# A mixer's recurrence over chunks and its gate, moved from the front of a kernel into the calls of its transformer

## The chip, the cores and the metric

The program runs on the 8 cores of one Trainium2 chip. Each core takes 2 of the 16 sequences and works alone; nothing passes between cores. The metric is the device time of the slowest core in microseconds (us). The engines are TensorE (PE in the profile, PEld for its weight loads), VectorE (DVE), ScalarE (ACT), GpSimd (POOL) and the queue that issues the transfers (SP).

## The reference

Two modules read the same input of 16 sequences x 256 tokens x 128 channels, and their outputs are added to it at the end.

The **mixer** projects queries, keys and values, passes them through a causal convolution of 4 taps and a SiLU, and cuts them into 4 heads of 32. A delta rule runs over chunks of 32 tokens. Inside a chunk it needs the inverse of a lower triangle T, which gives u = T v and w = T kb. Over the 8 chunks a state S of 32 x 32 per head is carried:

```
u_i = ui - wi @ S
o_i = qi @ S + attn @ u_i
S   = S * lam + ki.T @ u_i
```

Four streams then stand for each token: a short filter of the values (3 taps), a long one (63 taps), the delta rule's output and the values themselves. A gate takes mean, variance, maximum and norm of each stream and head, joins them to the token's input, runs a layer with GELU and a layer to 16 logits, a softmax with a floor, and weighs the four streams. The mixture is normalised by its root mean square and projected.

The **transformer** has 6 layers of local attention (16 heads of 64, window 32 and the one before, queries and keys normalised and rotated), each followed by a feed-forward layer with a norm ahead and a GELU gate.

## The kernel before, in words

The program is three blocks in a row; within a block each engine has its own list of instructions, written out by hand, and semaphores join them. There is no planner: the order of a list is the order of execution on that engine.

**normalise_input** loads weights, normalises the input and turns it. **delta_mixer** is the front: convolutions as shifted products, products of keys with keys and queries, eight bands of the long filter (line 814, copied out by ScalarE, line 434), the inverse by steps on DVE (lines 581, 585; turned at 587 and 588), two corner products (line 861), the blocks for u and w (line 837), and then the recurrence: for each of 8 chunks TensorE multiplies w by the state (line 888), DVE subtracts (line 727), TensorE forms the update (line 896), DVE applies it (line 731). Between those steps DVE does the statistics (helper `beside_scan`: sums at line 606, maxima 610, scalings 618, centring 620, variances 634, short taps 651 and 654). After the last step come the statistics of the delta stream, the norms by a square root on ScalarE, the gate's first layer (line 904), its GELU, the logits (line 907). ScalarE converts the transformer's first weights to a high part (line 143) and POOL subtracts to get the low part (line 147) beside the recurrence.

**local_transformer** runs over 12 units, a unit being one sequence in one layer, two to a layer. `pipeline(body)` issues 13 calls; in call k, `x` is unit k and `y` is unit k-1, and each engine's `body` interleaves the front half of `x` with the back half of `y`. In a call TensorE projects queries and keys (line 1743: three products of high and low parts), DVE rotates (lines 1475, 1481), POOL adds and scales (lines 1115, 1125), TensorE turns (line 1782) and scores (line 1805), DVE takes maxima and sums (lines 1529, 1537), POOL divides (line 1134), TensorE turns the probabilities and weighs the values (line 1844). Then follow the output projection (line 1871), the norm, the feed-forward part (lines 1910, 1920) and the residual (line 1598). At each new unit the input is split into a high part on ScalarE and a low part on DVE (line 1461, `low_half`). Where a layer ends (odd units), the next layer's 6 weight pieces are converted: `next_weights` on ScalarE (high) and on DVE (low, line 147). Values go to DRAM and come back as windows; there are two sets of windows and of turned queries, used in turn.

Call 0 also holds the rest of the mixer: softmax and probabilities on DVE (lines 1628 to 1650), four weighings and two additions on POOL (lines 1153, 1161, 1164), the root mean square by eleven dependent steps on DVE (`newton_rsqrt`), and the projection on TensorE (line 1943). The mixer's arrays lie in the second set of windows, which POOL zeroes afterwards, in calls 1 and 2; it zeroes the keys in call 0.

## Time and profile before

| | us |
|---|---|
| median of 3 runs | 606.99 |
| lowest and highest of them | 604.09, 607.77 |
| profiled execution | 604.32 |
| its span, core 0, the slowest | 602.4 |
| its fastest core | 597.4 |
| PE, DVE, ACT, POOL busy | 511.7, 432.2, 383.7, 332.0 |

The span runs from the first to the last instruction of a core. The profile shows one execution. Busy time is the union of an engine's instructions; a busy TensorE is not TensorE at its peak, since matmuls overlap and their ends are modelled. PEclk is the clock that TensorE was granted, as a share of 2.4 GHz. In a timeline a row is a run of like instructions: start, length, engine, line, operation, output<-input, shape, count, and in brackets the idle time ahead of it and what ended that. One fp32 product of 512 columns shows as two records.

### The profile page before, as it was taken

How to read it: one execution, taken by the hardware profiler on the slowest of the kernel's cores; microseconds unless marked ns; L12 is line 12 of the kernel's file. 1: busy time of each engine (PE TensorE's matmuls, PEld its weight loads, DVE VectorE, ACT ScalarE, POOL GpSimd, SP SyncE). 2: the span in 40 equal slices, each digit the busy share in tenths (PEclk: the TensorE clock that was granted, in tenths of full speed). 3: DMA queues.
4: the chain of work that ended last, by engine and by line, in shares of the span. 5: the costliest groups of instructions: out<-in, count | busy, mean ns of one | idle time of the engine just before them, and what ended most of it. 6: DMA issues, size and time to landing. Idle time of an engine off the chain costs nothing.

```text
span 602.4 us, 16434 instructions; the slowest of 8 cores (597.4 to 602.4 us)
## 1 busy us (share of the span) xinstructions
PE 511.7 (85%) x6378; PEld 395.1 (66%) x6378; DVE 432.2 (72%) x959; ACT 383.7 (64%) x765; POOL 332.0 (55%) x306
## 2 busy tenths in 40 slices
PE   0878545689979999989998899988999989999975
PEld 0768432357757777767786677866768667777753
DVE  3295782887778777797677976879768797777512
ACT  2234332257777677876779667786687766876633
POOL 3161313785975646756458565675655756656400
PEclk9975555689999999999999999999999999999997
DMA  6813002532343543424623247142571331723400
GB/s 151 261 37 109 4 2 67 189 86 50 97 106 115 149 129 96 108 76 140 177 72 98 53 171 202 39 117 52 175 187 50 112 71 17 200 63 98 115 1 9
DMA packets 25372, 60.99 MB, mean 101 GB/s; under 512 B 3920, under 2 KB 7248, under 8 KB 24528
## 3 DMA queue, kind: packets, MB, share of 16 engines
q1 hardware_dynamic: 25296, 59.95, 35.7%
q8 instruction: 51, 0.84, 0.7%
q14 instruction: 25, 0.20, 0.1%
HBM read 47.09 MB, written 12.85 MB: 99 GB/s over the span
## 4 chain that ended last, share of the span: by engine, by line
PE 58%; DVE 10%; ACT 8%; issue 5%; POOL 2%; ACTq 0%; DVEq 0%; POOLq 0%
PE bank L1743 16%; PE bank L1844 7%; PE bank L1871 7%; PE bank L1782 5%; PE bank L1805 5%; PE bank L1861 4%; PE bank L1828 4%; PE bank L1910 3%; DVE w_lo L147 2%; PE bank L1815 2%; PE bank L1920 2%; PE bank L1800 1%; PE bank L1887 1%; PE bank L1896 1%; DVE xs_lo L1461 1%
## 5 line engine op out<-in xcount | busy, mean ns | idle before, releaser
L1115 POOL TENSOR_TENSOR qk<-rot_a,rot_b 128x512 f32<-128x512 f32 x96 | 125.3, 1305 | 34.2 <-PE bank L1782 21.4
L1125 POOL TENSOR_TENSOR qk<-qk,rn 128x512 f32<-128x512 f32 x96 | 99.7, 1048 | 51.1 <-DVE rn L1506 49.4
L1134 POOL TENSOR_TENSOR pr<-pr,prec 128x512 f32<-128x512 f32 x48 | 55.6, 1159 | 85.8 <-DVE prec L1540 85.8
L1743 PE MATMUL bank<-w_hi,xs_hi 128*128 128x512 f32 x144 | 68.8, 478 | 11.1 <-DVE xs_lo L1461 8.8
L1240 ACT ACTIVATE sq<-bank 128x512 f32<-128x512 f32 x96 | 57.4, 598 | 28.9 <-DVE rot_b L1481 27.8
L1475 DVE TENSOR_TENSOR rot_a<-bank,rot 128x512 f32<-128x512 f32 x96 | 65.9, 686 | 9.4 <-PE bank L1743 7.3
L1782 PE MATMUL bank<-ident,qk 128*128 128x128 f32 x384 | 59.3, 278 | 10.0 <-POOL qk L1125 5.6
L1489 DVE TENSOR_REDUCE ss<-sq 128x8 f32<-128x512 f32 x96 | 63.8, 678 | 4.2 <-ACT sq L1240 2.9
L1262 ACT ACTIVATE kT<-bank 64x512 f32<-64x512 f32 x96 | 56.6, 590 | 15.7 <-PE bank L1782 14.5
L1481 DVE TENSOR_TENSOR rot_b<-bank,rot 128x512 f32<-128x512 f32 x96 | 65.4, 681 | 0.0
L1782 PEld LDWEIGHTS bank<-ident,qk 128*128 128x128 f32 x384 | 46.9, 143 | 25.2 <-POOL qk L1125 14.1
L1743 PE MATMUL bank<-w_lo,xs_hi 128*128 128x512 f32 x144 | 59.3, 411 | 0.0
L1743 PE MATMUL bank<-w_hi,xs_lo 128*128 128x512 f32 x144 | 58.9, 409 | 0.0
L1805 PE MATMUL bank<-kT,qT 128*32 128x128 f32 x1536 | 51.9, 276 | 0.0
L1805 PEld LDWEIGHTS bank<-kT,qT 128*32 128x32 f32 x1536 | 39.0, 109 | 12.3 <-issue 12.3
L1529 DVE TENSOR_REDUCE negmax<-bank 128x8 fp32r<-128x512 f32 x48 | 33.0, 688 | 17.5 <-PE bank L1805 17.3
L1871 PE MATMUL bank<-oT,wb 128*128 128x256 f32 x192 | 43.5, 379 | 0.7 <-ACT oT L1308 0.7
L1299 ACT ACTIVATE o_tok<-bank 128x512 f32<-128x512 f32 x48 | 28.7, 598 | 24.0 <-PE bank L1844 24.0
L1910 PE MATMUL bank<-xn,wb 128*128 128x256 f32 x144 | 37.8, 402 | 6.1 <-ACT xn L1323 6.1
L1743 PEld LDWEIGHTS bank<-w_hi,xs_hi 128*128 128x128 f32 x144 | 28.3, 197 | 22.2 <-DVE xs_lo L1461 11.7
L1871 PEld LDWEIGHTS bank<-oT,wb 128*128 128x128 f32 x192 | 35.6, 190 | 7.0 <-ACT oT L1308 2.3
L1248 ACT ACTIVATE qT<-bank 128x512 f32<-128x512 f32 x36 | 21.3, 591 | 25.2 <-PE bank L1782 25.1
(227 smaller groups left out, 1070.7 us busy)
## 6 DMA issues: line engine op xcount, KB each, us to landing
value_scratch<-v SPq DMA_DIRECT2D x24, 512.0 KB, 2.8
stage<-in_wqkv SPq DMA_DIRECT2D x6, 1536.0 KB, 6.6
vw_first<-value_scratch SPq DMA_DIRECT2D x36, 256.0 KB, 4.7
vw_last<-value_scratch SPq DMA_DIRECT2D x36, 256.0 KB, 4.6
d_band<-in_band SPq DMA_DIRECT2D x8, 512.0 KB, 6.2
wb<-in_wb_all SPq DMA_DIRECT2D x6, 576.0 KB, 6.2
wb<-in_wb_all SPq DMA_DIRECT2D x6, 512.0 KB, 4.3
vw_first<-value_scratch SPq DMA_DIRECT2D x12, 192.0 KB, 3.7
```

The lines of the kernel that those rows point to most:

```text
L1115: nc.gpsimd.tensor_tensor(qk[:, c % QK_SLOTS, :], rot_a[:, c % 2, :], rot_b[:, c % 2, :], ALU.add)\
L1125: nc.gpsimd.tensor_tensor(y, y, rn[:, x.q, 8 * c:8 * c + 8].unsqueeze(2).to_broadcast([P, 8, DH]), ALU.mult).then_inc(S["scaled"], 1)
L1240: nc.scalar.activation(sq[:, c % 2, :], ps_proj[c % 2][:, :], ACT.Square).then_inc(S["squared"], 1)
L1262: nc.scalar.activation(kT[rows, 4 * grp:4 * grp + 4, r, WIN + half * P:WIN + (half + 1) * P], ps_turn[rows, :].rearrange("p (c t) -> p c t ...
L1475: nc.vector.tensor_tensor(rot_a[:, c % 2, :].rearrange("p (h d) -> p h d", h=8), ps_proj[c % 2][:, :].rearrange("p (h d) -> p h d", h=8), ...
L1481: nc.vector.tensor_tensor(rot_b[:, c % 2, :].rearrange("p (h a d) -> p h a d", h=8, a=2), swapped, sin, ALU.mult).then_inc(S["rotated"], 1)
L1489: nc.vector.tensor_reduce(ss[:, 8 * c:8 * c + 8], sq[:, c % 2, :].rearrange("p (h d) -> p h d", h=8), AX.X, ALU.add).then_inc(S["summed"], 1)
L1743: mm = nc.tensor.matmul(out[:, :], x[:, q, half * P:(half + 1) * P], w[:, cols:cols + CK], start=n == 0, stop=n == 2)
L1782: mm = nc.tensor.transpose(ps_turn[:, i * P:(i + 1) * P], qk[:, c % QK_SLOTS, i * P:(i + 1) * P], ident[:, :])
L1805: mm = nc.tensor.matmul(bank[w * WIN:(w + 1) * WIN, c * P:(c + 1) * P].rearrange("p (r n) -> p r n", r=2), qT[:, x.q, 4 * e + c, q0:q0 + W ...
L1871: mm = nc.tensor.matmul(ps_c[:, 0:L], wo[:, c, :], oT[:, c, :], start=c == 0, stop=c == NPAIR - 1)
L1910: mm = nc.tensor.matmul(bank[:, i * L:(i + 1) * L], w1[:, g, c, :], xn[:, :], start=i == 0, stop=True, skip_group_check=True)
```

## The change

The recurrence, the statistics and the gate leave delta_mixer and become steps of the calls. Each step returns at once unless its unit is the one named: `SCAN, STATS, MID, LOGIT, MIX, JOIN = 0, 1, 1, 2, 4, 4`. A step on `x` runs in the call of that number, a step on `y` one call later. So the recurrence is in call 0; the statistics in call 1 (in the order values, long, short, delta); the gate's first layer in call 2; the logits in call 3; softmax, mixing and root in call 4; the mixture's scaling, its turning, the projection and its addition in call 5. The second load of the input is issued in call 3, and call 0's transfer of layer 1's weights goes behind the first window.

In the front, bands 6 and 7 go among the corner products, the front's part of the gate's first layer (line 827) leaves, the transformer's first low weights are subtracted on DVE instead of POOL, POOL zeroes windows and keys, and layer 0's other weights are loaded. There is one set of windows and of turned queries. The mixer's arrays get room of their own.

The order within the calls is changed too: scores 3, lowering 2 and weighing 0 of a unit, its scalings, its first division, its second exponential and its third maximum move ahead of the border between two calls, so that they are issued at the end of `x`'s call instead of the start of the next, and the conversion pieces lie differently. The diff, cut to its core:

```diff
-SLOTS = 4
+SLOTS = 2
+BANDS_FIRST = 6
+SCAN, STATS, MID, LOGIT, MIX, JOIN = 0, 1, 1, 2, 4, 4
+ORDER = (3, 1, 0, 2)
...
 # front, TensorE
+                for i in range(BANDS_FIRST):
+                    long_band(i)
                 pe.wait_ge(S["inv_n"], 1)
                 corner(0, lambda r, b: na_off[r:r + B, b, :], lambda r, b: inv_n[r:r + B, b, :], "low_mm")
+                long_band(BANDS_FIRST)
                 corner(NB * B, lambda r, b: low[r:r + D, b, :], lambda r, b: tT[r:r + D, b, B:C], "corner_mm")
+                for i in range(BANDS_FIRST + 1, NBAND):
+                    long_band(i)
...
 # front, DVE
+            low_weights(0)
+            low_weights(1)
+            add_corner()
+            head_values()
+            for n in range(2, 6):
+                low_weights(n)
+            turn_w(0)
+            turn_w(1)
...
 # transformer, POOL
+            def centre_stream(x, i):
+                if x.u != STATS: return
+                s = ORDER[i]
+                pool.wait_ge(S["stream_mean"], i + 1)
+                nc.gpsimd.tensor_tensor(tail.centred[i % 2], tail.streams[:, s, :, :],
+                                        tail.sums[:, s, :].unsqueeze(2).to_broadcast([P, NB, D]), ALU.subtract)
...
 # transformer, ScalarE (square_stream, mid_gelu, logits_out likewise)
+            def norm_stream(x):
+                if x.u != STATS: return
+                act.wait_ge(S["stats_out"], 4)
+                nc.scalar.preload_act_table_set(SQRT_TABLE)
+                nc.scalar.activation(tail.stat[:, :, 3:16:4].rearrange("p b f -> p f b"), tail.powers[:, :, :], ACT.Sqrt)
+                nc.scalar.preload_act_table_set(EXP_LN_TABLE)
...
 # transformer, DVE (short_tap, turn_short, top_stream, variance_stream, turn_stats likewise)
+            def scan_u(x, n):
+                if x.u != SCAN: return
+                dve.wait_ge(S["ws"], n + 1)
+                nc.vector.tensor_tensor(tail.ui[...], tail.uu[...], ps_c[:, 0:GS * D]..., ALU.subtract)
+            def scan_step(x, n):
+                if x.u != SCAN: return
+                dve.wait_ge(S["sd"], n + 1)
+                nc.vector.scalar_tensor_tensor(scan_state[next], scan_state[now], tail.hv[:, 0:1],
+                                               ps_c[:, GS * D:2 * GS * D]..., ALU.mult, ALU.add)
+            def sum_stream(x, i):
+                nc.vector.tensor_reduce(tail.sums[:, s, :], tail.streams[:, s, :, :], AX.X, ALU.add)
+                nc.vector.tensor_scalar(tail.sums[:, s, :], tail.sums[:, s, :], 1.0 / D, None, ALU.mult)
+            def stats_out(x):
+                nc.vector.tensor_copy(to_stat(0), sums)
+                nc.vector.tensor_tensor(powers, sums, sums, ALU.mult)
+                nc.vector.tensor_scalar(to_stat(1), spreads, 1.0 / D, None, ALU.mult)
+                nc.vector.scalar_tensor_tensor(powers, powers, float(D), spreads, ALU.mult, ALU.add)
...
             def body(x, y):          # DVE, as it is after; steps of the mixer at the right
                 gate_logits(x)       # MIX
                 sum_stream(x, 0), sum_stream(x, 1), short_tap(x, 0)
                 total(y, 1), low_half(x)
                 scan_u(x, 0), turn_mix(y)
                 ...
                 rotate(x, 0), scan_u(x, 1), rotate(x, 1), total(y, 3), scan_step(x, 1)
                 sum_squares(x, 0), top_stream(x, 1), rotate(x, 2)
                 gate_probs(x), scan_u(x, 2), sum_squares(x, 1), scan_step(x, 2), scan_u(x, 3), rotate(x, 3)
                 ...
                 turned_out(x, 4), next_weights(x, 0), next_weights(x, 1), norm_mix(x)
                 hidden(y, 0), polish(x, 2), scan_step(x, 7), top(x, 0)
                 hidden(y, 1), turn_scanned(x), add_mixer(y), hidden(y, 2), top(x, 1), total(x, 0)
                 layer_out(y), out_add(y), next_weights(x, 2), top(x, 2), next_weights(x, 3)
...
 # transformer, TensorE
+            def scan_read(x, n):     # w by the state, queries by the state
+                need(pe, S["scan_s"], n)
+            def scan_write(x, n):    # keys by u, then attn by u
+                pe.wait_ge(S["ui"], n + 1)
+            def gate_mid(x, c):
+                nc.tensor.matmul(bank[:, :], tail.w1a[:, cols], tail.stateT..., start=True, stop=False)
+                nc.tensor.matmul(bank[:, :], tail.w1b[:, cols], tail.statc, start=False, stop=True)
+            def gate_logit(x):
+                for c in range(2):
+                    nc.tensor.matmul(ps_p[:, :], tail.w2x[:, c, :], tail.hidden[c], start=c == 0, stop=c == 1)
             def body(x, y):          # as it is after
                 scan_read(x, 0), query_key(x, 0), turn_probs(y, 1), scan_write(x, 0), query_key(x, 1)
                 lower(y, 3), turn_heads(y, 0), weigh(y, 1), scan_read(x, 1), turn_probs(y, 2), scan_write(x, 1)
                 ...
                 mean(y), scan_write(x, 5), turn_qk(x, 1), project_mix(y), scan_read(x, 6), variance(y)
                 query_key(x, 7), scan_write(x, 6), scan_read(x, 7), gate_mid(y, 0), turn_qk(x, 2), value(x, 2)
                 gate_logit(y), turn_qk(x, 3), spread(y), scan_write(x, 7), value(x, 3), gate_mid(y, 1)
                 ...
                 ffn_out(y), lower(x, 1), turn_qk(x, 7), turn_output(y), score(x, 2), turn_probs(x, 0)
                 score(x, 3), lower(x, 2), weigh(x, 0)
```

## Rows read from the trace of the kernel before

**Rows 1.** The page's line of granted clock, 40 slices of the span, in tenths.
```profile
PEclk9975555689999999999999999999999999999997
```

**Rows 2.** The page's chain of waits, shares of the span by engine.
```profile
PE 58%; DVE 10%; ACT 8%; issue 5%; POOL 2%; ACTq 0%; DVEq 0%; POOLq 0%
```

**Rows 3.** Windows of the front: length, busy (instructions) of PE to POOL, clock, DMA, GB/s.
```profile
61.36:65.73 4.37, 3.53 (x123) 3.29 (x126) 1.81 (x7) 0.39 (x1) 0.00 (x0) 0.50 0.02 4
65.73:84.50 18.77, 10.48 (x513) 8.37 (x505) 17.70 (x48) 6.69 (x11) 8.81 (x6) 0.50 0.01 3
84.50:99.30 14.80, 7.56 (x8) 2.35 (x8) 4.35 (x13) 5.78 (x8) 0.00 (x0) 0.50 0.00 0
99.30:103.57 4.27, 0.00 (x0) 0.00 (x1) 3.53 (x12) 0.67 (x2) 3.52 (x4) 0.50 0.48 98
```

**Rows 4.** Windows of calls 0, 1 and 3, cut at each unit's first weighing.
```profile
103.57:141.67 38.10, 28.96 (x223) 19.95 (x227) 28.87 (x61) 17.36 (x35) 28.55 (x25) 0.74 0.47 143
141.67:181.86 40.19, 36.16 (x410) 28.16 (x405) 32.45 (x67) 30.80 (x60) 30.77 (x30) 1.00 0.29 77
...
220.65:259.40 38.75, 36.19 (x412) 28.21 (x408) 31.38 (x67) 30.69 (x60) 24.30 (x23) 1.00 0.30 80
```

**Rows 5.** Timeline of the front: the inverse's second transpose, three bands, a corner.
```profile
51.20 1.96 DVE L588 STREAM_TRANSPOSE d_tT<-d_inv 128x1024 f32<-128x1024 f32 x1
...
49.41 5.30 PE L814 MATMUL d_ps<-vw_last,d_band 128*64 128x8 f32 x96 [0.51 <-DMA d_band<-in_band]
55.73 1.90 PE L861 MATMUL d_ps<-d_inv_n,d_na_off 16*32 16x16 f32 x128 [1.03 <-ACT d_long_all L434]
```

**Rows 6.** POOL's groups: line, engine, operation, count | busy, mean ns | idle, releaser.
```profile
L147 POOL TENSOR_TENSOR w_lo<-stage,w_hi 128x512 fp32r<-128x512 f32 x6 | 8.8, 1502 | 21.3 <-ACT w_hi L143 21.3
...
L1153 POOL TENSOR_TENSOR vw_last<-vw_last,g_probs 128x512 f32<-128x512 f32 x4 | 4.3, 1105 | 0.7 <-DVE g_probs L1650 0.7
...
L1161 POOL TENSOR_TENSOR vw_last<-vw_last 128x1024 f32<-128x1024 f32 x1 | 2.4, 2378 | 0.0
```

**Rows 7.** Windows in call 0 (the root; late) and near the end.
```profile
118.00:120.00 2.00, 0.00 (x0) 0.00 (x0) 1.69 (x11) 0.00 (x0) 0.00 (x0) 0.91 0.73 196
124.00:126.00 2.00, 1.89 (x7) 1.10 (x6) 1.97 (x4) 1.38 (x3) 2.00 (x2) 0.50 0.00 0
586.00:590.00 4.00, 1.83 (x8) 1.45 (x8) 1.07 (x5) 0.72 (x4) 0.00 (x0) 0.66 0.00 0
```

**Rows 8.** Timeline of TensorE: the gate's first layer (its second half), the mixture's projection.
```profile
89.97 3.78 PE L904 MATMUL d_ps<-vw_last,d_w1b 128*128 128x512 f32 x4 [5.94 <-DVE vw_last L747]
...
129.36 1.16 PE L1943 MATMUL bank<-g_wout,vw_last 128*128 128x128 f32 x8 [0.25 <-DVE vw_last L1670]
```

**Rows 9.** Timeline of the recurrence: one product of a step, one update.
```profile
68.32 0.43 PE L888 MATMUL d_ps<-d_state,d_na 32*32 32x32 f32 x16 [0.34 <-DVE d_state L731]
...
69.71 0.28 DVE L731 SCALAR_TENSOR_TENSOR d_state<-d_state,g_hv,d_ps 128x64 f32<-128x64 f32 x1 [0.17 <-PE d_ps L896]
```

**Rows 10.** Single lines, ns least/median/most: reduction, scaling, tap, table load.
```profile
L634 DVE TENSOR_REDUCE d_svar<-d_sqr x4: 679/680/686, 80.7 to 87.8; 128x16 f32<-128x512 f32 x4
...
L618 DVE TENSOR_SCALAR d_ssum<-d_ssum x4: 159/164/1039, 67.2 to 86.2; 128x16 f32<-128x16 f32 x4
...
L654 DVE SCALAR_TENSOR_TENSOR d_shortc<-d_vpad,d_filt,d_shortc x2: 1312/1468/1623, 69.9 to 71.3; 128x512 f32<-128x512 f32 x2
...
L1349 ACT ACT_TABLE_LOAD  x12: 1283/1283/1283, 169.5 to 590.6; - x12
```

**Rows 11.** Timeline of the border between two layers, DVE and TensorE (calls 5, 6).
```profile
331.48 2.09 DVE L147 TENSOR_TENSOR w_lo<-stage,w_hi 128x512 fp32r<-128x512 f32 x2
...
337.24 1.26 DVE L1461 TENSOR_TENSOR xs_lo<-state,xs_hi 128x256 fp32r<-128x256 f32 x1
...
335.27 0.48 PE L1815 MATMUL bank<-negmax,ident_r 128*128 128x512 f32 x1 [1.04 <-DVE negmax L1529]
...
338.56 0.50 PE L1743 MATMUL bank<-w_hi,xs_hi 128*128 128x512 f32 x1 [0.70 <-DVE xs_lo L1461]
```

More of the change, by code:

```diff
@@ new lines, in turn_scanned, with short_tap @@
+            def turn_scanned(x):
+                if x.u != SCAN:
+                    return
+                dve.wait_ge(S["od"], L // C)
+                nc.vector.transpose(tail.streams[:, 2, :, :].rearrange("p b d -> p (b d)"), ps_o[:, :]).then_inc(S["scanned"], 1)
+            def short_tap(x, k):
+                if x.u != STATS:
+                    return
+                out = tail.spare[:, :, :].rearrange("p (s n) d -> p s (n d)", s=GS)
+                taken, tap = tail.vpad[:, :, SPAN - SHORT + 1 + k:SPAN - SHORT + 1 + k + L], tail.filt[:, k:k + 1]
+                if k == 0:
+                    nc.vector.tensor_scalar(out, taken, tap, None, ALU.mult).then_inc(S["short_steps"], 1)
+                else:
+                    dve.wait_ge(S["short_steps"], k)
+                    nc.vector.scalar_tensor_tensor(out, taken, tap, out, ALU.mult, ALU.add).then_inc(S["short_steps"], 1)
@@ L1838, in weigh @@
                 need(pe, S["o_out"], x.u * 4 + k)
+                if k == 0 and x.u == SCAN:
+                    pe.wait_ge(S["scanned"], 1)
+                if k == 0 and x.u == MID + 1:
+                    pe.wait_ge(S["mid_gelu"], 2)
                 if e == 0:
-                    need(pe, S[f"vw_in{slot(x, half)}"], landed(x, half))
+                    need(pe, S[f"vw_in{half}"], 64 * (x.u + 1))
                 for c in range(NPAIR // 2):
@@ new lines, in gate_mid @@
+            def gate_mid(x, c):
+                if x.u != MID:
+                    return
+                pe.wait_ge(S["statc"], 1)
+                if c == 0:
+                    need(pe, S["p_turned_out"], (x.u + 1) * 4)
+                else:
+                    need(pe, S["o_out"], (x.u + 1) * 4)
+                bank, cols = (ps_p, ps_o)[c], slice(c * P, (c + 1) * P)
+                nc.tensor.matmul(bank[:, :], tail.w1a[:, cols], tail.stateT[:, :, :].rearrange("p a t -> p (a t)"), start=True, stop=False)
+                nc.tensor.matmul(bank[:, :], tail.w1b[:, cols], tail.statc, start=False, stop=True).then_inc(S["mid"], 1)
```

857 lines of the change are left out of this document (415 added, 442 removed).

## The prediction

> **What bounds the kernel now.** I read the page's line of the granted clock first [rows 1]: over the fourth to seventh of its forty slices (45 to 105 of 602.4 us) TensorE is granted half clock, later nearly all. The chain of waits [rows 2] runs over TensorE for 58%; it follows the work back only to 99 us, so the front has to be read from windows. Those of the front [rows 3] show a serial stretch: the last block product ends at 65.73, the first projection of unit 0 starts at 103.57, and in these 37.84 us TensorE is busy for 10.48 + 7.56 + 0 us at clock 0.50, DVE for 17.70, 4.35 and 3.53. The recurrence with the statistics is bound by DVE, the gate by one engine waiting for the next, and nothing of the transformer lies beside them. The windows of the calls [rows 4] I cut at each unit's first product of probabilities with values ("the weighing"), because the cyclic order around it is nearly the same in both kernels. An undisturbed call takes 38.75 us with TensorE busy for 36.19 and DVE for 31.38: TensorE bounds it, DVE has 7.4 us left. So work moves from a stretch bound by latency into one bound by TensorE, with DVE second.
>
> **A, the start of the transformer.** In the new order bands 6 and 7 stand among the corner products instead of ahead of them. The inverse's first transpose ends at about 51.3, where the second starts [rows 5]; then come the first corner product (1.90), a band (5.30/3 = 1.77), the second corner product (1.9) and a band (1.77), to 58.6, and the blocks for u and w as in the first window [rows 3], 4.37, to 63.0. Their last copy and transpose and the split of unit 0's input into two halves, four hand-overs of 0.4 to 0.7, I set at 2.6: first projection at 65.6. **A = -38.0** (bounds -36.5 and -39). Six low-weight subtractions move from POOL to DVE in front of that; four lie beside the block products and two in DVE's wait for the corner, so I take zero. The layer-0 weights now load ahead of the late bands; bands wait 0.5 us for their DMA today [rows 5], and TensorE would wait for the inverse anyway: zero. POOL's zeroing of values and keys goes to where POOL idles in the front: zero; without that cover it would hold up v and k times beta, which the block products need only 20 us later.
>
> **B, call 0.** Today its 38.10 us [rows 4] hold the mixing, on POOL 4.3 + 2.4 us and a last addition [rows 6]; the root of the mixture, whose eleven dependent steps on DVE fill 118 to 120 while TensorE does nothing [rows 7]; and one projection on TensorE, 1.16 [rows 8]. All that leaves. In comes the recurrence: eight steps, each a product (0.43), a subtraction on DVE, a product and an update on DVE (0.28) [rows 9], about 1.7 us in a row or 13.6 in all with nothing beside it. Each wait is queued ahead of something: TensorE's second product of a step waits for DVE with the next query projection behind it, DVE's update waits for TensorE with the next rotation behind it. Call 0 has no second unit, so TensorE (28.96 of 38.10 busy) and DVE (28.87) have room; I let half of the 13.6 show, against some 8 us removed: **B = -1** (bounds -5 and +6).
>
> **C, call 1, the statistics.** Twelve reductions, three taps and one transpose of 128x512 at 0.68, and eight small operations at 0.16 [rows 10]: 10.9 + 1.3 = 12.2 us of DVE. Beside POOL, DVE's scalings and two-operand operations take longer: 1.04 instead of 0.16, and 1.31 to 1.62 for a tap [rows 10], while POOL's low-weight subtractions ran [rows 6]. Eleven of the new operations are of that kind; POOL will be busy for some 60% of the call (24.30 of 38.75 today [rows 4], and four centrings more), and half of a 1.2 us operation is left on average: 11 x 0.6 x 0.6 = 3.9. DVE then has 31.4 + 12.2 + 3.9 = 47.5, and I leave 2 us of waits: 49.5 against 40.19. **C = +9.3.** Bounds: +4 (no blocking, all waits filled) and +17 (each of the eleven blocked by 0.88, 4 us of waits, and ScalarE's two extra table loads of 1.28 [rows 10], behind which the GELU stands and then the next scores).
>
> The Trainium skill, page "SBUF — State Buffer", section "Who interferes with whom", says that VectorE and GpSimd share one port pair under an exclusive lock: a scaling in a two-port mode, or a VectorE operation with two SBUF inputs, blocks or is blocked for a whole instruction, and a reduction never. The trace agrees: the rows just named show blocked scalings and taps. Without that rule call 1 would cost 3.9 us less and the forecast would be 580.
>
> **D and E, calls 2 and 3.** The gate's first layer has four products where two took 3.78 us at clock 0.50 [rows 8]; at full clock four take 3.8. TensorE is the bound, so they count in full, and two GELUs ahead of ScalarE's next exponential add some: **D = +4.5** (3.8 to 6). The logits are two such products, 1.9: **E = +2.2** (1 to 3). The waits for the GELU and the logits ahead of the turning of probabilities guard a bank and should be met when reached. The input's second load stands on SP behind both windows of call 3 and waits for products issued a call earlier: zero. In call 0 the weights of layer 1 go behind the first window on SP; ScalarE needs them a call later: zero.
>
> **F, call 4.** Softmax and probabilities fill DVE for 3.5 of 4.27 us today [rows 3], the root takes 2 us [rows 7] and a reduction; POOL mixes for some 8 us. DVE gets to 31.4 + 6.5 = 38, all of the call, and the pieces stand badly: the logits ahead of the split of the next input, the root ahead of the last polish of the norms. **F = +5** (1 to 9). **G, call 5:** projection 1.16 and two DVE operations, **+1.5** (1 to 3).
>
> **H, the layer boundary.** Where a new layer begins, TensorE waits 1.04 for a maximum and 0.70 for the split of the input [rows 11], since DVE does two low-weight subtractions (2.09) ahead of the residual and the split itself takes 1.26 beside POOL. The new order puts the residual ahead of them and takes the last subtraction from in front of the split. Five boundaries at 1.74 are 8.7; two stand at calls that I have as full of DVE work: **H = -5** (0 to -8.7). The other moves across the call's border (scores, weighing, scaling, maxima) keep their neighbours in the cycle: zero, hidden by products that stand ready in TensorE's queue; without that cover 0.2 to 0.5 a call. One set of values and turned queries instead of two costs nothing as long as the scores and the weighing of one unit are issued ahead of the next unit's values and keys, and TensorE's order has it so.
>
> **Sum.** 602.4 - 38.0 - 1 + 9.3 + 4.5 + 2.2 + 5 + 1.5 - 5 = 580.9 us of span; 1.9 us lie around it (the run took 604.32): 582.8. The median of the three runs, 606.99, is 2.7 above the profiled one, which is near their lowest; I add half: **584 us**.
>
> **Rivals.** (1) Statistics and softmax fall into DVE's idle 7 us, and the boundaries are all saved: C +4, F +1, H -8.7 give 571. For it: reductions of 0.68 are not slowed. Against: 12 us do not fit into 7. Chance 0.14. (2) DVE is blocked nearly always: C +17, F +9 give 596. For it: both taps of today were blocked. 0.16. (3) The recurrence does not overlap, so that the change does not do what it says, and call 0 is longer by the 18.77 us that it takes today: 584 + 19 = 603. Against: the room on both engines. 0.06. (4) Slower, by the clock. TensorE was still granted 0.50 at 124 to 126, 20 us into the transformer, and fell to 0.66 near the end with 1.83 of 4 us busy [rows 7]. If small products and waits for DVE hold it at 0.50 through calls 0 and 1, call 1 has 72.3 us of TensorE work (2 x 36.16) against my 49.5, and call 0 has 42.9 (28.96 x 0.74/0.50) with its 9.1 idle, 15 more than forecast: 584 + 23 + 15 = 622. It decides once half clock lasts to the end of call 1. Against: it rose at 126 with projections alone (1.89 of 2 busy just before), and call 1 has a second unit's beside them. 0.05. Forecast 0.55; elsewhere 0.04.
>
> **Numbers.** The forecast's terms, not all at one end, give 577 to 591. With (1) at 571 and (2) at 596 beside it, 572 to 598 leaves out (3), (4), about half of (1) and little else, under 0.2. Faster by over 1%, under 601 (1% is about what a measurement of this kernel tells from no change), are the forecast, (1) and (2), 0.85, and most of what lies elsewhere: 0.88. Within 1% is (3), 0.06; slower (4) and a rest, 0.06.
>
> **What would show it.** A: first projection at 65 to 67. B: first weighing near 103. C: cut at the weighings, call 1 near 49.5 with DVE over 90% busy and scalings of up to 1 us. D, E: calls 2 and 3 longer by their products. F: call 4 near 44. H: the waits of 1.04 and 0.70 gone in calls 5 to 9. Clock: 1.00 from some 25 us after the first projection. A clock of 0.50 in call 1 would make the prediction wrong, as would waits of several us on the recurrence in call 0, or calls 6 to 10 longer than 38.75.

## The result, and the profile after

The changed kernel takes **583.1 us** at the median of its four runs, against 605.54 for the kernel before on the same chip. The ratio is **0.955, 95% interval 0.948 to 0.963**; the two runs that it uses took 577.33 and 579.95, the other two 586.25 and 632.09. The forecast was 584, the range 572 to 598: near the median of all four, and 4 and 7 us above the two that the ratio uses. The profiled execution took 579.95 us, its span 578.1, against 602.4 before. (In some executions the cores of one die run at a lower clock throughout; the ratios leave those out, and of one experiment below only the other die is read.)

From the page of the changed kernel: busy time of the engines, the granted clock over forty slices, and the chain of waits by engine.

```profile
PE 513.9 (89%) x6378; PEld 393.9 (68%) x6378; DVE 432.1 (75%) x948; ACT 383.0 (66%) x764; POOL 315.9 (55%) x296
...
PEclk9985597997999999998999999999999999999997
...
PE 58%; POOL 11%; DVE 8%; issue 8%; ACT 3%; POOLq 0%; ACTq 0%; DVEq 0%
```

TensorE is as long busy as before, in a span 24 us shorter. Half clock now fills only the fourth and fifth slice, where four stood before [rows 1]; single digits of 7 or 8 behind them, inside calls that carry the mixer's work, are new.

I cut the transformer as the prediction did. Call k runs from the first weighing of unit k-1 to that of unit k; call 0 begins with the first projection. Windows of the changed kernel's slowest core (stretch, its length, busy time of PE, PEld, DVE, ACT, POOL, granted clock, DMA share, GB/s): calls 0 to 5, then 7 and 8.

```profile
66.86:106.06 39.20, 33.48 (x687) 22.20 (x687) 25.34 (x62) 16.30 (x33) 19.24 (x17) 0.84 0.47 123
106.06:153.93 47.87, 40.53 (x410) 30.31 (x409) 42.77 (x91) 35.67 (x67) 28.64 (x26) 0.93 0.24 64
153.93:194.17 40.24, 39.57 (x418) 29.92 (x417) 31.38 (x69) 30.03 (x58) 23.24 (x21) 1.00 0.52 147
194.17:233.13 38.96, 37.98 (x413) 29.05 (x412) 31.22 (x65) 31.11 (x61) 23.49 (x22) 1.00 0.33 85
233.13:278.20 45.07, 38.96 (x409) 29.05 (x409) 38.70 (x92) 29.28 (x58) 30.88 (x27) 0.96 0.47 132
278.20:316.45 38.25, 37.63 (x417) 29.25 (x417) 34.29 (x70) 30.52 (x60) 23.90 (x22) 1.00 0.29 81
...
354.18:392.05 37.87, 36.78 (x409) 28.27 (x408) 31.93 (x67) 30.56 (x60) 23.90 (x22) 1.00 0.33 91
392.05:429.76 37.71, 36.64 (x409) 28.30 (x408) 30.59 (x68) 28.22 (x56) 23.20 (x21) 1.00 0.53 146
```

Against the kernel before, cut at the start of each first weighing (up to 0.2 us ahead of the cuts in rows 4):

| | before | after | difference | forecast |
|---|---|---|---|---|
| to the first projection (A) | 103.57 | 66.86 | -36.7 | -38.0 |
| call 0, recurrence (B) | 37.92 | 39.20 | +1.3 | -1 |
| call 1, statistics (C) | 40.37 | 47.87 | +7.5 | +9.3 |
| call 2, gate's first layer (D) | 38.60 | 40.24 | +1.6 | +4.5 |
| call 3, logits (E) | 38.88 | 38.96 | +0.1 | +2.2 |
| call 4, softmax and mixing (F) | 38.59 | 45.07 | +6.5 | +5 |
| call 5, projection (G) | 38.88 | 38.25 | -0.6 | +1.5 |
| calls 6 to 10 (H) | 193.54 | 188.88 | -4.7 | -5 |
| call 11 and the end | 72.05 | 72.77 | +0.7 | 0 |
| span | 602.4 | 578.1 | -24.3 | -21.5 |

The table sets the slowest core of one execution beside the slowest of the other. In the changed kernel the first projection starts at 64.3 to 67.5 us, by core (99.1 to 103.6 before). The eight cores agree on calls 2, 3 and 5 to 0.05 us; call 1 takes 47.4 to 48.0 and call 4 45.0 to 45.7. They differ in **call 0: 34.7 to 41.8 us**, where before all eight took 37.9. With the start of each core this makes spans of 570.3 to 578.1, and the slowest core is the time.

### The profile page after: what moved, and what is told of

The parts are those of the page before. It is cut to its first block, busy times and chain, and to the rows that moved or that the text cites. A ratio compares the mean times of both kernels' runs of the same rounds, so it can differ in the third digit from the quotient of the medians.

```text
span 578.1 us, 16411 instructions; the slowest of 8 cores (570.3 to 578.1 us)
## 1 busy us (share of the span) xinstructions
PE 513.9 (89%) x6378; PEld 393.9 (68%) x6378; DVE 432.1 (75%) x948; ACT 383.0 (66%) x764; POOL 315.9 (55%) x296
## 3 DMA queue, kind: packets, MB, share of 16 engines
q1 hardware_dynamic: 25296, 59.95, 37.9%
## 4 chain that ended last, share of the span: by engine, by line
PE 58%; POOL 11%; DVE 8%; issue 8%; ACT 3%; POOLq 0%; ACTq 0%; DVEq 0%
PE bank L1700 13%; PE bank L1762 8%; PE bank L1838 7%; PE bank L1811 6%; POOL qk L901 5%; PE bank L1739 5%; PE bank L1877 5%; POOL qk L911 4%; PE bank L1791 3%; PE bank L1828 3%; PE bank L1887 2%; PE bank L1757 2%; PE bank L1772 2%; DVE rot_b L1302 2%; DVE rot_a L1296 1%
## 5 line engine op out<-in xcount | busy, mean ns | idle before, releaser
L920 POOL TENSOR_TENSOR pr<-pr,prec 128x512 f32<-128x512 f32 x48 | 51.2, 1067 | 72.5 <-DVE prec L1361 72.3
L1739 PE MATMUL bank<-ident,qk 128*128 128x128 f32 x384 | 61.2, 284 | 5.4 <-issue 2.9
L1700 PE MATMUL bank<-w_lo,xs_hi 128*128 128x512 f32 x144 | 58.1, 404 | 0.0
L1762 PE MATMUL bank<-kT,qT 128*32 128x128 f32 x1536 | 53.4, 281 | 0.0
L1811 PE MATMUL bank<-vw,pT 128*32 128x128 f32 x1536 | 51.9, 276 | 0.0
L1762 PEld LDWEIGHTS bank<-kT,qT 128*32 128x32 f32 x1536 | 40.2, 112 | 14.0 <-issue 13.8
L1062 ACT ACTIVATE pr<-bank 128x512 f32<-128x512 f32 x48 | 28.7, 598 | 26.9 <-PE bank L1772 26.8
L1811 PEld LDWEIGHTS bank<-vw,pT 128*32 128x32 f32 x1536 | 39.0, 109 | 8.8 <-issue 8.3
L1071 ACT ACTIVATE pT<-bank 128x512 f32<-128x512 f32 x48 | 28.8, 600 | 18.7 <-PE bank L1791 18.2
```

The source lines that it names most:

```text
L1700: mm = nc.tensor.matmul(out[:, :], x[:, q, half * P:(half + 1) * P], w[:, cols:cols + CK], start=n == 0, stop=n == 2)
L1739: mm = nc.tensor.transpose(ps_turn[:, i * P:(i + 1) * P], qk[:, c % QK_SLOTS, i * P:(i + 1) * P], ident[:, :])
L1762: mm = nc.tensor.matmul(bank[w * WIN:(w + 1) * WIN, c * P:(c + 1) * P].rearrange("p (r n) -> p r n", r=2), qT[:, 4 * e + c, q0:q0 + WIN], ...
L1811: mm = nc.tensor.matmul(ps_o[w * WIN:(w + 1) * WIN, c * P:(c + 1) * P].rearrange("p (r d) -> p r d", r=2), pT[:, k % 2, c, w * WIN:(w + 1) ...
```

## The experiments

**The load of layer 1 later.** In the middle of call 0 TensorE stands still on some cores. First the timeline of the changed kernel's slowest core (start, length, engine, line, operation, count, idle time ahead and what ended it):

```profile
89.72 0.22 PE L1933 MATMUL bank<-g_atT,g_ui 32*32 32x32 f32 x2
92.05 0.32 PE L1933 MATMUL bank<-g_atT,g_ui 32*32 32x32 f32 x14 [2.10 <-issue]
```

The windows around it:

```profile
90.00:92.00 2.00, 0.00 (x0) 0.00 (x0) 1.00 (x2) 1.16 (x3) 2.00 (x3) 1.00 1.00 306
92.00:94.00 2.00, 1.91 (x21) 1.29 (x21) 0.00 (x1) 0.70 (x2) 0.36 (x1) 0.82 0.89 313
94.00:96.00 2.00, 1.21 (x5) 0.85 (x5) 1.31 (x5) 0.30 (x2) 0.73 (x1) 0.50 0.88 351
```

TensorE stops behind the second of sixteen products, and its row names nothing that it waits for (`issue`), while the 16 DMA engines are full; the clock goes to 0.50 a little later and stays there to 100 us. The experiment moves a load out of this place:

```diff
+                if x.u == 1:
+                    sp.wait_ge(S["valued"], 1)
+                    next_wqkv(y)
...
                 window(x, 0)
-                if x.u == 0:
-                    next_wqkv(x)
                 window(x, 1)
```

> The load of layer 1's projection weights (1.5 MB) leaves call 0 and is issued once unit 0's first weighing is done, at the start of call 1. In the changed kernel call 0, from the first projection to the first weighing, is 34.7 to 37.6 us on six cores and 39.2 and 41.8 us on the two on which TensorE stands still for 2.1 and 2.8 us in the middle of the sixteen small products of one step of the recurrence, while the DMA engines are full, and is granted 0.50 for the 8 us behind. Theory (the stall is TensorE's own code arriving late behind that load): no such stall of more than 0.9 us on any core, no half clock after 80 us in call 0, call 0 at 34 to 36.5 us on all cores, slowest core 574 to 575 us of span in place of 578.1, spread of the cores 4 to 5 us in place of 7.8; call 1 within 1 us of 47.9. Rival (the stall belongs to that place in the code, or to the windows' transfers, whatever else is loaded): stalls and spread as before, 578. Second rival: the load now delays ScalarE's conversion in call 1, which grows by 3 us or more, 578 to 580.

Measured: call 0 at 33.7 to 37.4 us, spans of 571.0 to 574.0, median 576.93, ratio 0.953 (0.948 to 0.957), an interval that overlaps the changed kernel's; call 1 at 47.4 to 48.0, so the second rival falls. But two cores still stall, for 0.91 and 1.21 us, and in a later run with the load in the same place (below) two stall for 1.49 and 2.10. Counted over the traces: with the early load (nine kernels, 72 cores) the stall is 0.92 us on average, at most 2.85; with the late one (two kernels, 16 cores) 0.46, at most 2.10. It is always at the same product. So the load seems to make it longer, but it is not its only cause.

What ends the stall stands in the same traces. Among the DMA queues the page of the changed kernel lists one of the kind "instruction" (packets, MB, share):

```profile
q8 instruction: 51, 0.84, 0.7%
```

These are packets of 16 KB. On the slowest core one of them begins at 89.06 us and ends at 90.39, and the product goes on at 92.05. On 64 of the 88 cores counted above the product waits, and on each of them it starts 1.18 to 1.77 us (1.54 on average) after such a packet has ended; on the 24 others it became due 1.59 us or more after it. So the stall ends when instructions have arrived, as the theory has it, though not only behind that load. With the early load the packet's end lies 0.76 us ahead of the moment at which the product is due, with the late one 1.19, on average. Why it is late on some cores and not on others stays open.

**Without the recurrence.**

```diff
             def scan_read(x, n):      # scan_write, scan_u, scan_step likewise
+                return
...
             def turn_scanned(x):
-                dve.wait_ge(S["od"], L // C)
-                nc.vector.transpose(streams[2], ps_o)
+                nc.vector.transpose(streams[2], tail.uu)
```

> Leaves out the recurrence (its products, subtractions and updates in call 0); u stands in for the delta stream. It prices term B. Theory (half of the 13.6 us of the recurrence shows, as in the sum): call 0 falls from 34.7 us on an undisturbed core to about 28 us. Rival (the recurrence lies wholly beside the projections and call 0 is set by the chain of unit 0 alone): 33.5 to 35 us, as with it. Calls 1 and later unchanged at 47.9, 40.2, 39.0, 45.1 in both.

Measured: call 0 at 30.3 to 31.7 us; the product at which TensorE stood is gone, and with it the stall. The two cores of the changed kernel without a stall took 34.7 and 34.9 there. At the same mean clock of 0.95 it is 34.7 against 30.3, so the recurrence itself shows with 4.3 of its 13.6 us: between the theory's half and the rival's nothing. On the slowest core, with stall and half clock, it costs 8. Call 1, expected unchanged, gives some of that back: without the recurrence it takes 48.2 or 50.2, and calls 0 and 1 together 79.2 to 81.4 against 82.1 and 82.8 on the two cores without a stall. Why call 1 is longer there no run shows.

**The norms without a square root.**

```diff
-                nc.scalar.preload_act_table_set(SQRT_TABLE)
-                nc.scalar.activation(stat[...], powers, ACT.Sqrt)
-                nc.scalar.preload_act_table_set(EXP_LN_TABLE)
+                nc.scalar.activation(spreads, powers, ACT.Ln)
+                nc.scalar.activation(stat[...], spreads, ACT.Exp, scale=0.5)
```

> The norms of the streams are taken as exp(0.5 ln x) with the tables that are already loaded, in place of a square root that needs two table loads of ScalarE in front of the GELU of call 1; one small operation on DVE (0.2 us) is added. Theory (the feed-forward in call 1 is held by ScalarE's table loads: DVE waits 2.4 us there for the GELU, TensorE 1.6 us for the bank, and the clock falls to 0.61): call 1 falls from 47.9 to 44.5 to 45.5 us. Rival (DVE's list of work alone sets call 1, 42.8 of 47.9 us busy): 47.3 to 48.1, the waits only move.

Measured: call 1 at 45.7 to 46.9 us, 1.1 to 2.2 less: not all of the theory's 2.4 to 3.4, but clear of the rival's 47.3 to 48.1. The waits of DVE for the GELU in call 1 (engine, tile and line, what it waited for: total, times, longest), in the changed kernel:

```profile
DVE gate L1410 <- ACT gate L1144: 2.4, 1, 2.4
```

In this one, on a core where the call took 45.74:

```profile
DVE gate L1410 <- ACT gate L1144: 0.3, 1, 0.3
```

And that call's window:

```profile
103.19:148.93 45.74, 38.94 (x410) 29.35 (x409) 42.99 (x92) 33.10 (x66) 28.19 (x26) 0.96 0.25 68
```

DVE's work is the same (42.99 against 42.77), the wait is gone, and 2 us of the call with it. TensorE's wait for the norm (below) is still there, with 2.94 us on this core.

**Softmax and mixing one call later.**

```diff
-SCAN, STATS, MID, LOGIT, MIX, JOIN = 0, 1, 1, 2, 4, 4
+SCAN, STATS, MID, LOGIT, MIX, JOIN = 0, 1, 1, 2, 5, 5
```

> The softmax, the mixing and the root are done in call 5 in place of call 4, the projection of the mixture in call 6. Call 4 opens a layer: projections wait there for weights that DVE converts (2.5 us behind the softmax). Theory (the mixer's steps cost what they push back on DVE in front of a layer's first projections): call 4 falls from 45.1 to 37.8 us, call 5 rises from 38.3 to 41 to 43, call 6 from 37.7 to 38.5; 2.5 to 4 us less in all. Rival (the price is the chain from mixing to root itself, wherever it stands): call 5 at 44.5 to 46, nothing won.

Measured: call 4 at 37.9, as expected, but call 5 at 45.7 to 48.1 and call 6 at 40.1. Calls 4 to 6 take 123.7 to 126.1 us together, against 121.0 to 121.7 in the changed kernel. The theory falls: away from a layer's opening the same steps cost more, not less.

**The statistics split over two calls.**

```diff
+SCAN, STATS, MID, LOGIT, MIX, JOIN = 0, 2, 2, 3, 5, 5
+STATS_OF = (1, 1, 2, 2)     # values and long in call 1, short and delta in call 2
```

> The statistics of the values and the long filter stay in call 1, with the short taps; those of the short and the delta stream, the norms and their turning go to call 2. The gate's first layer then falls into call 3, the logits into call 4, softmax and mixing into call 5, as in the run before. Theory (call 1 is bound by DVE's list, 42.8 of 47.9 us busy, with ScalarE's table loads behind): 5.5 us of DVE and the table loads leave call 1, which falls to 41 to 43 us; call 2, which loses the gate's products, stands at 40 to 42 with half the statistics; call 3 at 40 to 40.5, call 4 at 39 to 39.5; calls 1 to 4 are 163 us together against 172.1 less 7.2, that is 164.9. Rival (the price is paid once per stream wherever it stands): calls 1 and 2 together 88 us, as now (47.9 + 40.2).

Measured: call 1 at 41.9 to 42.2, as the theory has it; but call 2 at 43.7 to 46.3 in place of 40 to 42. Calls 1 to 4 are 165.2 to 167.8 us, against 164.6 to 165.1 in the run before, whose softmax stands in the same call: nothing is won, and the rival is nearer. The windows of the two calls on the best core:

```profile
99.61:141.50 41.89, 37.76 (x410) 28.18 (x409) 38.30 (x79) 31.63 (x62) 26.58 (x24) 1.00 0.30 78
141.50:185.22 43.72, 39.06 (x410) 30.47 (x409) 35.38 (x80) 32.34 (x61) 25.25 (x23) 0.91 0.47 135
```

TensorE's longest wait in the second of them, from the timeline:

```profile
167.68 1.04 PE L1864 MATMUL bank<-ident,rstd 128*128 128x128 f32 x4 [2.62 <-DVE rstd L1328]
```

In call 2 DVE is idle for 8.3 us and yet late: variances and closing operations stand between the two steps of the norm's root, TensorE waits 2.62 us for that, and the call's mean clock is 0.91.

**One step of TensorE's order put back.**

```diff
-                turn_qk(x, 4)
                 ffn_in(y, 0)
+                turn_qk(x, 4)
```

> One step of TensorE's order goes back to what it was before the change: the first feed-forward product again stands ahead of the fifth turning of queries and keys. In the calls that hold nothing of the mixer the change took about 0.95 us from every call (38.6 and 38.9 became 37.7 and 37.9), odd and even alike, where the forecast had given 5 us to five boundaries. Theory (half of that is the wait for the normed input, 0.45 us a call, which the swapped turning now covers): calls 6 to 10 at 38.15 to 38.35. Rival (all of it is the two waits at the boundary): no difference, 37.7 and 37.9.

Measured: calls 6 to 10 at 37.94 to 38.04 us on six cores: the wait for the normed input is back with 0.75 us, one of 0.22 elsewhere goes, 0.2 us a call. That is half of the theory's amount, and the rival's zero falls too. In call 4 the same swap costs more: 46.1 to 46.5 us in place of 45.0 to 45.7.

**DVE's low-weight subtractions put back.**

```diff
                 total(y, 1)
+                next_weights(y, 4)
                 low_half(x)
-                next_weights(y, 4)
...
+                next_weights(x, 1)
+                next_weights(x, 2)
                 layer_out(y)
-                next_weights(x, 2)
```

> DVE's six low-weight subtractions go back to where they stood before the change: one ahead of the copy of turned queries and two ahead of the residual, one behind it, and one again ahead of the split of the next input. Theory (step H: the waits of 1.04 us for the third maximum and of 0.70 for the split come from there): calls 6 to 10 alternate by 0.5 to 1.0 us above 37.7 and 37.9. Rival (the waits went because scores and weighing were moved ahead of the border): within 0.2 us of 37.7 and 37.9.

Measured: calls 6, 8 and 10 at 39.3 to 41.2 us, 7 and 9 at 37.56: a pair is 1.3 to 3.2 us longer. Calls 2 and 4 are longer too, 42.1 to 45.7 and 47.3 to 48.5. The wait for the split of the input is back, 1.69 us; the wait of 1.04 for a maximum is not. The waits of TensorE that the change took out, in the timeline of the kernel before (calls 7 and 8; those of 0.45 and 0.22 stand in both calls, 1.04 in call 7 alone, 0.70 in call 8 alone):

```profile
400.37 1.13 PE L1910 MATMUL bank<-xn,wb 128*128 128x256 f32 x4 [0.45 <-ACT xn L1323]
...
404.32 0.38 PE L1800 MATMUL bank<-mask,ident_b 128*128 128x512 bf16 x1 [0.22 <-ACT gate L1363]
...
412.74 0.48 PE L1815 MATMUL bank<-negmax,ident_r 128*128 128x512 f32 x1 [1.04 <-DVE negmax L1529]
...
416.04 0.50 PE L1743 MATMUL bank<-w_hi,xs_hi 128*128 128x512 f32 x1 [0.70 <-DVE xs_lo L1461]
```

The one that is new, in the changed kernel's call 7:

```profile
379.01 0.63 PE L1739 MATMUL bank<-ident,qk 128*128 128x128 f32 x4 [0.22 <-POOL qk L911]
```

The wait for the normed input in the kernel with the swapped product:

```profile
375.10 1.13 PE L1877 MATMUL bank<-xn,wb 128*128 128x256 f32 x4 [0.75 <-ACT xn L1104]
```

The wait for the split with DVE's subtractions put back:

```profile
319.39 0.50 PE L1700 MATMUL bank<-w_hi,xs_hi 128*128 128x512 f32 x1 [1.69 <-DVE xs_lo L1282]
```

**Call 4, its steps in other places.** The timeline of the changed kernel: three waits of TensorE in call 4, and what lies behind the third: POOL's two additions of the mixture and ScalarE's square of it.

```profile
235.09 0.50 PE L1700 MATMUL bank<-w_hi,xs_hi 128*128 128x512 f32 x1 [0.87 <-DVE xs_lo L1282]
...
248.51 0.47 PE L1700 MATMUL bank<-w_hi,xs_hi 128*128 128x512 f32 x1 [2.50 <-DVE w_lo L154]
...
258.90 0.60 PE L1854 MATMUL bank<-mean_w,xsq 128*128 128x1 f32 x4 [2.07 <-ACT xsq L1097]
...
254.17 2.38 POOL L952 TENSOR_TENSOR g_shared<-g_shared 128x1024 f32<-128x1024 f32 x1
256.62 1.26 POOL L955 TENSOR_TENSOR g_spare<-g_shared 128x512 f32<-128x512 f32 x1
...
257.92 0.63 ACT L1191 ACTIVATE g_shared<-g_spare 128x512 f32<-128x512 f32 x1 [1.62 <-POOL g_spare L955]
```

The mixture's square stands ahead of the norm's square in ScalarE's list and waits for POOL. The edit moves each of the three out of the way:

```diff
 # DVE
-                gate_logits(x)            # first of the call
                 low_half(x)
+                gate_logits(x)
...
-                gate_probs(x)             # behind rotate(x, 2)
                 next_weights(y, 5)
+                gate_probs(x)
+                norm_mix(y), turn_mix(y)  # the root, a call later
 # POOL
                 scale(x, 0), scale(x, 1)
-                sum_mix(x)
+                mix(x, 0), mix(x, 1)      # 2 and 3 behind later scalings
...
                 add(x, 6)
+                sum_mix(x)
 # ScalarE: square_mix(x) from ahead of square_centred(y) to behind the GELUs
```

> The same work of call 4 in other places of the queues: on DVE the logits behind the split of the input and the probabilities behind the last low-weight subtraction; on POOL the weighings behind the scalings, the sum of the mixture behind the seventh addition; on ScalarE the mixture's square behind the GELUs in place of ahead of the norm's square; the root at the start of call 5. Theory (call 4's 45.1 us are three waits of TensorE, 0.87 us for the split, 2.50 for the low weights, 2.07 for the norm's square, with the clock falling to 0.75 behind the last): call 4 at 39.5 to 41, call 5 at 39 to 40.5 (38.3 now), 3 to 5 us less in all. Rival (the amount of work on DVE and POOL, 38.7 and 30.9 us busy, sets the call): 44 to 45 and 39 to 40, nothing won.

Measured: call 4 at 43.3 on seven cores, call 5 at 41.1 to 42.5; 1 to 2.5 us **lost**. Of the three waits 4.9 us went, and call 4 is only 1.8 shorter. Two rows of call 4 in the timeline show what is late instead:

```profile
252.53 0.63 PE L1739 MATMUL bank<-ident,qk 128*128 128x128 f32 x4 [1.35 <-POOL qk L911]
253.92 1.22 PE L1863 MATMUL bank<-ident,rstd 128*128 128x128 f32 x4 [0.76 <-DVE rstd L1327]
```

And the window around them:

```profile
251.00:256.00 5.00, 2.89 (x12) 2.30 (x12) 4.58 (x12) 3.35 (x8) 4.00 (x5) 0.73 0.73 184
```

**Call 4, a smaller rearrangement.** The logits behind the split, the last subtraction ahead of the probabilities, the sum of the mixture and its square later; the root stays.

> A smaller rearrangement of call 4: logits behind the split of the input and the last low-weight subtraction ahead of the probabilities on DVE; the weighings stay where the changed kernel has them; the sum of the mixture five steps later on POOL; its square behind the norms' second root on ScalarE; the root where it was, ahead of the first gated product. In the run before, the three waits of 0.87, 2.50 and 2.07 us had gone but call 4 fell only from 45.1 to 43.3, with new waits for POOL's scalings and a clock of 0.73, and the root cost call 5 what it had cost call 4. Theory (what stands on DVE ahead of the sums of squares and the floor, and on POOL ahead of the scalings, comes back as a wait of the turnings; only what lies in DVE's wait for the GELU is free): call 4 at 42 to 43.5, call 5 at 38.3 as in the changed kernel, so 2 to 3 us less in all. Rival (POOL and DVE simply have too much work in call 4): 44.5 to 45.5.

Measured: call 4 at 45.5 to 48.7, and the subtraction's new place costs calls 2, 6, 8 and 10 0.77 us each (38.49 for 37.72 in calls 6 to 10). Theory and rival both miss: it is worse than either.

**Call 4, its parts left out**, one at a time: the probabilities on DVE, and the weighings on POOL.

```diff
             def gate_probs(x):     # first kernel
+                return
...
             def mix(x, s):         # second kernel
+                return
             def sum_mix(x):        # one addition of two streams
```

> Leaves out the seven small operations on DVE behind the gate's exponential (two normalisations and the floor), 2.6 us from 242.8 to 245.5 in the changed kernel, so that the streams are weighed with the bare exponentials; POOL's weighings, the sum and the root stay. Three rearrangements of call 4 have won nothing, so its parts are taken out one at a time. Theory (what stands on DVE ahead of a rotation is paid in full there, since the rotations feed the sums of squares, the scalings and the turnings that TensorE waits for): call 4 falls from 45.1 to 42 to 43. Rival (POOL's 9.9 us of mixing set the call): 44.5 to 45.1.

> Leaves out POOL's four weighings and the first of its two additions; the second stays as one addition of two streams (1.3 us), so that of 9.9 us on POOL 8.5 go. DVE's softmax and root stay. Theory (DVE's list is what counts, POOL is idle enough): call 4 at 44 to 45.1. Rival (POOL's additions of rotated halves and its scalings queue behind the mixing, DVE waits 2.3 us for one of them and TensorE 2.07 behind it): call 4 at 41 to 42.5.

Measured: call 4 at 43.8 to 45.0 without the probabilities, 45.0 to 45.7 with all its parts; at 42.1 and 43.7, on two cores each of the die that is read, without the weighings. The first's rival (44.5 to 45.1) holds on four cores of eight and its theory on none; the second's rival (41 to 42.5) holds on two cores of four. What TensorE waits for in call 4 without the probabilities, from the timeline:

```profile
239.78 0.47 PE L1690 MATMUL bank<-w_hi,xs_hi 128*128 128x512 f32 x1 [0.47 <-DVE w_lo L154]
...
250.97 0.60 PE L1844 MATMUL bank<-mean_w,xsq 128*128 128x1 f32 x4 [2.44 <-ACT xsq L1097]
```

Without the weighings:

```profile
243.04 0.47 PE L1695 MATMUL bank<-w_hi,xs_hi 128*128 128x512 f32 x1 [2.15 <-ACT sq L1018]
...
251.89 0.61 PE L1849 MATMUL bank<-mean_w,xsq 128*128 128x1 f32 x4 [0.53 <-ACT xsq L1092]
```

Each shortens one of the two long waits to some 0.5 us and leaves the other (in the second kernel the first wait ends with ScalarE's square). So neither theory holds alone: DVE's softmax makes most of the first wait, POOL's mixing the second.

**Both that helped.** The late load and the norms without a square root in one kernel.

> The later load of layer 1's weights and the norms without a square root together. Theory (the two are independent: one takes the stall out of call 0, the other 1.1 to 2.2 us out of call 1): call 0 at 33.7 to 37.4 us, call 1 at 45.7 to 46.9, median 574 to 576 us, ratio to the kernel before 0.947 to 0.952. Rival (ScalarE or the load stands in call 1 instead, where both now fall): call 1 at 47.5 or more, 576.5 to 578.

Measured: median **574.67 us** (573.43 to 577.4), ratio 0.949 (0.944 to 0.954), call 1 at 45.7 to 46.9. This is the fastest of the kernels that leave nothing out. Against the changed kernel the intervals of the ratios overlap, and what is sure is call 1's gain. Call 0 takes 34.3 to 35.1 us on six cores, but 39.4 and 39.5, outside the theory's 33.7 to 37.4, on the two that stall for 1.49 and 2.10.

## Why the time came out as forecast, and which steps missed

The span came out 2.8 us below the forecast's 580.9 because its steps erred in both directions: on the slowest core the start and call 0 were 3.6 us dearer, the calls behind them 6.4 us cheaper. That the two nearly cancel is luck, and so is the agreement of 584 with the median of 583.1, since the two runs that the ratio uses lie 4 and 7 us below it. What was right is the kind of the gain: a stretch bound by latency goes, and its work costs much less beside TensorE's.

**A** missed by 1.3 us, within its bounds; the forecast of 65.6 lies in the middle of the eight cores' starts. The order in the front is the predicted one (timeline of TensorE):

```profile
51.95 1.43 PE L681 MATMUL d_ps<-d_inv_n,d_na_off 16*32 16x16 f32 x90 [1.08 <-DVE d_inv_n L563]
...
57.82 1.15 PE L681 MATMUL d_ps<-d_tT,d_low 32*32 32x16 f32 x71 [0.75 <-issue]
...
60.72 3.90 PE L672 MATMUL d_ps<-d_vkb,d_tT 32*32 32x64 f32 x128
...
66.86 0.79 PE L1700 MATMUL bank<-w_hi,xs_hi 128*128 128x512 f32 x1 [0.54 <-DVE xs_lo L1282]
```

The blocks for u and w start at 60.72 in place of 58.6; two stalls within the corner products (0.26 and 0.75) are half of that, and are of the same kind as in call 0: each ends 1.3 to 1.5 us after a packet of instructions. The hand-over of 2.6 measured 2.24 (64.62 to 66.86).

**B** is the step that failed in kind. What left call 0 is worth 7.6 us at most (30.3 against 37.9), near the 8 that I set. "Half of the 13.6" shows with 4.3 us, less than I gave, and on a core without a stall call 0 is 3 us shorter than before, better than forecast. What the step left out is a stall inside the recurrence's many small products, and the 7 to 10 us of half clock that follow on the two cores where it is longest. The load of layer 1's weights in call 0, which I put at zero, seems to add some 0.5 us to that stall. The first weighing came at 106.1 in place of 103.

**C** was near in its sum, 7.5 for 9.3, with two terms off against each other. DVE was to be busy for 47.5 us and was for 42.77; idle 2 and was 5.1. Two of the four sums, 1.5 us, run ahead of the cut, in call 0. Blocking was sized at 3.9 and is about 1.3: the second tap took 1.53 us and the third 0.70, and of three scalings in the call one took 0.62 for 0.17. (The upper bound, added up as it is written, is +19.7 and not +17: the table loads are missing from it.)

```profile
107.69 1.53 DVE L1482 SCALAR_TENSOR_TENSOR g_spare<-g_vpad,g_filt,g_spare 128x512 f32<-128x512 f32 x1
...
111.17 0.70 DVE L1482 SCALAR_TENSOR_TENSOR g_spare<-g_vpad,g_filt,g_spare 128x512 f32<-128x512 f32 x1
...
111.33 1.44 POOL L920 TENSOR_TENSOR pr<-pr,prec 128x512 f32<-128x512 f32 x1 [2.65 <-DVE prec L1361]
```

The second tap began 0.13 us behind a division of POOL and was the one that waited; the third began ahead of one, and then POOL's took 1.44 us in place of 1.04 to 1.11. The Trainium skill, page "SBUF — State Buffer", section "Who interferes with whom", has either engine hold the other up for an instruction. The trace agrees with that; what it does not bear out is my count of eleven operations blocked at such odds. In place of blocking stood what the upper bound had named, the two table loads ahead of the GELU, worth 1.1 to 2.2 us, and a norm whose steps wait in DVE's list. TensorE's two waits for that norm are each followed by half clock; the one of 1.58 us behind the GELU is not. The two, from the timeline of call 1:

```profile
130.03 0.60 PE L1854 MATMUL bank<-mean_w,xsq 128*128 128x1 f32 x4 [1.47 <-ACT xsq L1097]
...
136.76 0.71 PE L1863 MATMUL bank<-ident,rstd 128*128 128x128 f32 x4 [2.15 <-DVE rstd L1327]
```

The windows around them:

```profile
128.00:130.00 2.00, 0.56 (x4) 0.32 (x4) 2.00 (x4) 1.79 (x5) 2.00 (x3) 1.00 0.60 120
...
132.00:134.00 2.00, 2.00 (x9) 1.56 (x8) 1.45 (x4) 1.47 (x6) 0.48 (x1) 0.50 0.00 0
134.00:136.00 2.00, 0.61 (x4) 0.37 (x2) 2.00 (x6) 0.81 (x2) 0.00 (x0) 0.94 0.00 0
...
138.00:140.00 2.00, 2.00 (x8) 1.53 (x7) 1.47 (x4) 1.76 (x5) 2.00 (x4) 0.50 0.03 4
```

**H** had half of the mechanism, in too narrow a place. The waits of 1.04 and 0.70 are gone. Putting DVE's subtractions back brings the wait for the split back and costs 1.3 to 3.2 us a pair of calls, so that one came from there, as the step says. The wait for the maximum does not come back with them; which of the other moves took it away was not tested. And the rows of calls 7 and 8 of the kernel before show that the waits for the normed input (0.45) and the gate (0.22) went too, in both of them. So the gain is not 1.74 at each of five boundaries, less what full calls eat; it is 4.7 / 5 = **0.93 us in every call** of 6 to 10. If it holds in calls 1 to 5 as well (assumed: there it can't be seen apart, though the swap alone made call 4 longer, and the subtractions put back made calls 2 and 4 longer), it is some 9 us in all, and what the steps beside it cost is 0.93 above the table: C 8.4, D 2.6, E 1.0, F 7.4, G 0.3.

**D, E, G** were then too dear by 1 to 2 us each. I counted the products in full on a bound TensorE (3.8 and 1.9) and added for ScalarE. In the trace they take just that, 3.76 and 1.88, but they partly fill idle time, of which an undisturbed call has 1.1 us (36.78 of 37.87 busy).

**F** is 7.4 for 5, within 1 to 9. The parts I named are the right ones, in two waits: softmax ahead of a subtraction (2.50) and POOL's sum ahead of ScalarE's two squares (2.07), with the clock at 0.50 for some 3 us behind the second. Neither can be taken out alone for its full length, and three other orders were no better over calls 4 to 6. The root, which I put at 2 us, seems free where the change has it: DVE does it from 267 to 270 us, and from 262 us to the end of call 4 TensorE waits for nothing longer than 0.16 us. No run leaves it out by itself; moved with the mixture's scaling and turning to the start of call 5 it was part of a loss of 2.9 to 4.2 there.

**Rivals.** Of the first (absorbed) only H came; the second (blocked nearly always) falls by the taps; the third (no overlap) by the 4.3 us, and its 603 counts twice the 6.8 us of the recurrence that the forecast already lets show: 596 would follow from it; the fourth by the clock, which reached 1.00 at 73 us and fell only for stretches.

**Signs.** Two of the prediction's own signs of being wrong came in part: a clock of 0.50 stood in call 1 for some 7 of 47.87 us, and two cores waited 2.1 and 2.8 us in the recurrence. DVE was busy for 89% of call 1, just short of the 90 named.

## What to carry to other kernels

Here a step moved into a filled pipeline cost by what stands behind it in its engine's list, more than by its length: look for the place where that engine waits anyway, and keep it from between two steps of a serial chain such as a norm. Cut a cyclic kernel at a marker and compare every call, the undisturbed ones too: an order changed for one call changes all. With several cores read the call that differs between them; the slowest sets the time.

## What the runs showed of the hardware

Two things were not expected. One is a stall of TensorE of up to 2.85 us, always at the same product of the recurrence, with no wait named in the profile and of another length on each core; it was 0.92 us on average with 1.5 MB of weights loading beside it, 0.46 without. It ends 1.2 to 1.8 us after a 16 KB packet of the instruction queue, on all 64 cores that had it. The other is that a short idle time of TensorE can be paid twice: behind waits of 1.47 and 2.15 us in call 1 it ran at 0.50 for some 3 us each time. Not every wait is followed by that: without the weighings a core waited 2.15 us in call 4 and kept a clock of 1.00 through the call. Call 1 with the same instructions took 47.43 us at a mean clock of 0.96 and 50.39 at 0.90 on two cores of one run, the one with DVE's subtractions put back.
